# Graph attention layer: another order of instructions in the head and the last turns, and 12 gathered slots in place of 13 in eight of sixteen pairs of blocks

## The chip, the cores and the metric

The kernel runs on one core of a Trainium2 chip. The metric is the device time of one execution in microseconds (us), and the time of a version is the median of its runs. The profile shows one execution: its times are counted from the start of its span. PE is TensorE, DVE is VectorE, ACT is ScalarE, POOL is GpSimd and SP is SyncE; SP and POOL issue the transfers.

## The reference

One layer of a graph transformer on 4096 nodes of 128 values. `adj` is 4096 x 4096 of int32, symmetric with ones on its diagonal; a row has about five ones. Attention looks only at a node's neighbours.

```python
qkv = layer_norm(x, g1, be1) @ w_qkv
q, k, v = (qkv[:, 0], qkv[:, 1], qkv[:, 2])          # 8 heads of 16
scores = jnp.einsum('nhd,mhd->hnm', q, k) * SCALE
scores = jnp.where((adj != 0)[None, :, :], scores, -jnp.inf)
attn = jax.nn.softmax(scores, axis=-1)
out = jnp.einsum('hnm,mhd->nhd', attn, v).reshape(n, DIM)
x = x + out @ w_proj + b_proj
h2 = layer_norm(x, g2, be2)
ff = jax.nn.gelu(h2 @ w1 + b1) @ w2 + b2
return x + ff
```

## The kernel before

**What is done.** The 4096 rows are 32 blocks of 128 rows, in 16 pairs. The head computes q, k and v of all rows and stores k and v side by side in `kv_table` in HBM. All of `adj` has to be read, 2 MB a block. For each block `make_mask` (ACT, L657) squares the loaded rows into bf16, `find_keys` (PE) folds the 4096 columns eightfold into 512 sums that carry the column's number, and `search` (DVE, MAX8, L929) takes the eight largest as keys. `share` puts the keys of the two blocks of a pair side by side, `slot_numbers` (ACT, L664 to L669) makes row numbers of them (`idx`), and `gather` (POOL, L559) then fetches for each of T = 13 slots one row of `kv_table` for each partition, one indirect DMA a slot. The rows themselves (slots 0 and T + 1) come by `load_self` (SP). Two blocks have 8 keys each; the T slots overlap in the middle, so that 5 slots belong to the first block alone, 5 to the second alone, and 3 to whichever of the two has a key there. Rows that don't fit into this (more than 9 ones in a row, two columns that fold onto one, or too many in the pair of rows) are flagged.

**Turns.** A turn p handles pair p on DVE: `head_sums`, `shut_empty`, `maximum`, `less_maximum` make the scores of pair p out of products made a turn earlier; `products(p + 1)` (L1066 and L1076) waits for the gathers of the next pair; `weights(p)` waits for ACT's exponentials of pair p; `weigh(p)` (L1138) makes weighted values. PE sums them over the slots (`sum_block`, L1448), multiplies by `wproj` (`attention_out`, L1459 and L1465) and adds x; ACT keeps the results (`keep_sum`, `keep_x2`). Each group of four blocks then has its second layer norm (`moments`, `deviation`, `scale_rows`, `normalise`), transposes, and two products of the feed-forward part (`up` or `up_late`, gelu on ACT, `down`). The first 11 turns (SEARCHED) also search the blocks that are still to come: 2 in a turn, 3 in turns 3, 5, 7 and 9.

**The flagged rows.** After turn 10, DVE makes flags of all rows, PE counts them (`flag_sums`) and lists their numbers (`list_rows`), and POOL fetches their rows of `adj`, q and x into two virtual blocks V0 and V1, which hold up to 128 rows each. Their neighbours are found without folding (`v_keys` on PE, 16 MAX8 at L1247), their k and v are gathered with 17 and 9 slots, and they go through attention and feed-forward behind pair 15. Their results overwrite the ordinary ones at the very end (L599). Turns 11 to 15 and the virtual blocks are written out by hand for each engine.

**What sets the order.** Each engine runs its own instructions in the written order and waits at semaphores; nothing is scheduled by a planner. Buffers that tie engines together: `adj_sb` and `mask` hold two blocks each, so SP may load block b only when mask b - 2 is made; `slots` holds three pairs, so `gather(p)` and `load_self(p)` wait until `weigh(p - 3)` is done. In the head, the loads of blocks 0, 1, 3 and 4 go to `adj_sb` and the load of block 2 to `work`.

Of the kernel before, what the change touches and what calls it, by code (L numbers as in the profile page):

```python
# [50 lines left out]
T = 13  # L51
SHARED = 2 * KEEP - T
ALONE = T - KEEP
ENTRY = T + 2
RINGP = 3
B_ROW = T + 1 - KEEP
# [22 lines left out]
SOUGHT = blocks_sought()  # L79

# [22 lines left out]
def graph_layer(nc, x, adj, w_qkv, w_proj, b_proj, w1, b1, w2, b2, g1, be1, g2, be2, out, force_dense=False):  # L103
# [8 lines left out]
    with ctx:  # L112
# [253 lines left out]
        OLD_MOMENTS, OLD_SCALE, NEW_MOMENTS = range(2, 12, 2), range(3, 13, 2), (12, 14)  # L366
        FLAG_SUMS, FLAG_STEPS = 6, 15
# [52 lines left out]
        def _(sp):  # L420
# [56 lines left out]
            for p in range(NP):  # L477
                if 1 <= p < NP - 2:
                    load_self(p + 2)
# [29 lines left out]
        def _(pool):  # L509
# [53 lines left out]
            def gather(p):  # L563
# [4 lines left out]
                for s in range(T):  # L568
# [37 lines left out]
        def _(act):  # L606
# [53 lines left out]
            def slot_numbers(p):  # L660
# [31 lines left out]
            make_mask(2)  # L692
# [3 lines left out]
            keep_q_rows(1)  # L696
            make_mask(3)
# [104 lines left out]
            normalise(5)  # L802
            exponentials(13)
            keep_sum(12)
            keep_rows_T(5)
            keep_x2(12)
            keep_result(4)
# [4 lines left out]
            keep_x2(13)  # L812
            deviation(6)
            normalise(6)
            keep_result(5)
            keep_rows_T(6)

            exponentials(15)
            keep_sum(14)
            keep_x2(14)  # L820
            gelu_up(6, banks=LAST_UP)

            keep_sum(15)
            keep_x2(15)
            exponentials(V0)
# [866 lines left out]
```

## Time and profile before

| | us |
|---|---|
| median of 3 runs (414.61 to 416.83) | 414.73 |
| the profiled execution | 414.48 |
| its span | 412.6 |
| busy: PE, DVE, ACT, POOL | 291.4, 277.3, 246.7, 255.8 |
| DMA packets' time, SP's queue and POOL's queue, share of 16 engines' span | 53.5% and 20.0% |

The profiled execution's own time and its span differ by 1.9 us. No engine is busy for more than 71% of the span, so the time is set by who waits for whom, and that differs from stage to stage: a head up to about 52 us, a long stretch with searches up to about 280 us, and a tail without searches.

### The profile page before, as it was taken

How to read it: one execution, taken by the hardware profiler on the slowest of the kernel's cores; microseconds unless marked ns; L12 is line 12 of the kernel's file. 1: busy time of each engine (PE TensorE's matmuls, PEld its weight loads, DVE VectorE, ACT ScalarE, POOL GpSimd, SP SyncE). 2: the span in 40 equal slices, each digit the busy share in tenths (PEclk: the TensorE clock that was granted, in tenths of full speed). 3: DMA queues.
4: the chain of work that ended last, by engine and by line, in shares of the span. 5: the costliest groups of instructions: out<-in, count | busy, mean ns of one | idle time of the engine just before them, and what ended most of it. 6: DMA issues, size and time to landing. Idle time of an engine off the chain costs nothing.

```text
span 412.6 us, 5248 instructions
## 1 busy us (share of the span) xinstructions
PE 291.4 (71%) x1671; PEld 207.1 (50%) x1688; DVE 277.3 (67%) x572; ACT 246.7 (60%) x313; POOL 255.8 (62%) x283
## 2 busy tenths in 40 slices
PE   0988094436566678789969896885297879797980
PEld 0765063116345355558546664744274367677670
DVE  4895040819659767675948784886997996897650
ACT  1583494570755856997697879774038456543650
POOL 6220077777777775776777777777777777770001
PEclk9999687685998959989989998998589999999996
DMA  8989999796899798979999998993393424561010
GB/s 222 340 341 262 419 402 359 278 357 252 322 343 387 232 403 325 389 267 398 397 340 339 392 360 274 400 322 113 78 406 109 121 60 125 89 141 25 21 32 13
DMA packets 43838, 107.87 MB, mean 261 GB/s; under 512 B 10969, under 2 KB 33679, under 8 KB 39456
## 3 DMA queue, kind: packets, MB, share of 16 engines
q1 hardware_dynamic: 27552, 82.52, 53.5%
q0 software_dynamic: 11712, 24.77, 20.0%
q10 hardware_dynamic: 4544, 0.21, 0.8%
q8 instruction: 15, 0.25, 0.3%
q14 instruction: 15, 0.12, 0.1%
HBM read 109.47 MB, written 8.52 MB: 286 GB/s over the span
## 4 chain that ended last, share of the span: by engine, by line
PE 24%; DVE 18%; DMA 18%; issue 17%; POOL 13%; ACT 8%; POOLq 1%; SPq 0%; ACTq 0%; DVEq 0%
DMA adj_sb<-in_adj 12%; POOL slots L559 11%; PE ps L1448 6%; ACT mask L657 4%; DVE pv L1138 3%; DMA work<-in_adj 3%; PE ps L1387 3%; DMA slots<-kv_table,idx 3%; PE ps L1408 2%; PE ps L1508 2%; DVE sc L1083 2%; PE ps L1498 2%; DVE vcand L1247 2%; PE ps L1516 1%; DVE work L1076 1%
## 5 line engine op out<-in xcount | busy, mean ns | idle before, releaser
L559 POOL DMA_INDIRECT slots<-kv_table,idx x208 | 209.6, 1008 | 89.1 <-issue 83.1
L657 ACT ACTIVATE mask<-adj_sb 128x4096 bf16<-128x4096 int32 x31 | 111.9, 3609 | 16.6 <-DMA adj_sb<-in_adj 16.5
L1408 PE MATMUL ps<-mask,ident_w 128*128 128x512 bf16 x240 | 64.5, 414 | 40.8 <-ACT mask L657 34.6
L1448 PE MATMUL ps<-ident,pv 128*128 128x128 f32 x628 | 77.9, 286 | 16.8 <-DVE pv L1138 16.8
L1448 PEld LDWEIGHTS ps<-ident,pv 128*128 128x128 f32 x628 | 76.7, 202 | 21.7 <-issue 13.0
L1076 DVE TENSOR_TENSOR work<-slots,ps 128x2304 f32<-128x2304 f32 x16 | 40.9, 2554 | 49.7 <-DMA slots<-kv_table,idx 49.0
L1408 PEld LDWEIGHTS ps<-mask,ident_w 128*128 128x128 bf16 x256 | 25.2, 103 | 71.8 <-ACT mask L657 31.4
L1083 DVE TENSOR_REDUCE sc<-work 128x144 f32<-128x2304 f32 (+2 forms) x18 | 44.5, 2473 | 0.1
L1138 DVE TENSOR_TENSOR pv<-slots,ps 128x1152 f32<-128x1152 f32 x32 | 41.9, 1350 | 0.5
L1459 PE MATMUL ps<-xs,ident 128*128 128x256 f32 x32 | 11.6, 444 | 25.8 <-ACT oT L720 25.8
L559 POOL DMA_INDIRECT adj_sb<-kv_table,vidx x24 | 24.0, 1001 | 7.3 <-issue 7.3
L1498 PEld LDWEIGHTS ps<-w_sb,work 128*128 128x128 f32 x192 | 23.1, 194 | 4.3 <-issue 4.3
L929 DVE MAX8 keys<-ps 128x8 f32<-128x512 f32 x16 | 11.1, 696 | 19.4 <-PE ps L1413 19.4
L1498 PE MATMUL ps<-w_sb,work 128*128 128x128 f32 x192 | 23.1, 275 | 0.0
L929 DVE MAX8 other_keys<-ps 128x8 f32<-128x512 f32 x16 | 11.1, 692 | 16.8 <-PE ps L1413 16.8
L599 POOL DMA_INDIRECT out_rows<-xn,vrow x2 | 2.0, 996 | 31.6 <-DVE xn L1288 31.3
L715 ACT ACTIVATE ex<-sc 128x144 f32<-128x144 f32 (+2 forms) x18 | 5.7, 316 | 24.3 <-DVE sc L1109 24.3
L737 ACT ACTIVATE work<-ps,b_col 128x512 f32<-128x512 f32 (+1 forms) x32 | 18.9, 661 | 2.1 <-PE ps L1484 2.1
L1459 PEld LDWEIGHTS ps<-xs,ident 128*128 128x128 f32 x32 | 5.1, 196 | 28.8 <-ACT oT L720 28.8
L649 ACT ACTIVATE xnT<-ps,ln_cols 128x512 f32<-128x512 f32 (+1 forms) x9 | 6.8, 753 | 19.4 <-PE ps L1473 19.4
L1484 PE MATMUL ps<-xnT,w_sb 128*128 128x512 f32 x40 | 18.0, 592 | 0.0
L1387 PE MATMUL ps<-wqkv_sb,pv 128*128 128x256 f32 x64 | 17.1, 417 | 0.1
(188 smaller groups left out, 469.7 us busy)
## 6 DMA issues: line engine op xcount, KB each, us to landing
adj_sb<-in_adj SPq DMA_DIRECT2D x31, 2048.0 KB, 9.6
slots<-kv_table SPq DMA_DIRECT2D x16, 256.0 KB, 10.0
slots<-kv_table,idx POOLq DMA_INDIRECT x208
kv_table<-slots SPq DMA_DIRECT2D x3, 1024.0 KB, 6.1
xs<-in_x SPq DMA_DIRECT2D x4, 512.0 KB, 7.2
work<-in_adj SPq DMA_DIRECT2D x1, 2048.0 KB, 11.6
out_rows<-res SPq DMA_DIRECT2D x8, 256.0 KB, 4.2
q_table<-qs SPq DMA_DIRECT2D x1, 2048.0 KB, 18.2
```

The lines of the kernel that those rows point to most:

```text
L559: pool.indirect_dma_start(out=dst, out_offset=None, in_=table, in_offset=bass.IndirectOffsetOnAxis(ap=row.bitcast(U32), axis=0), bounds_ch ...
L657: act.activation(mask[:, j, :], place, ACT.Square, accum_out=degree[:, b:b + 1]).then_inc(s_mask, 1)
L737: act.activation(into[:, c, 0:w], ps[:, banks[c], 0:w], ACT.Gelu_apprx_tanh, bias=b1_col[:, c:c + 1]).then_inc(s_g, 1)
L929: dve.max(out=dst, in_=ps[:, KEYS + m % 2, :]).then_inc(s_cand, 1)
L1076: dve.tensor_tensor(out_rows_4, k_rows, q_rows, ALU.mult).then_inc(s_score, 1)
L1083: dve.tensor_reduce(sc[:, 0:n, :].rearrange("p s h -> p (s h)"), prod[:, 0:n, :].rearrange("p s (h e) -> p (s h) e", e=DH), axis=AX_X, op= ...
L1138: dve.tensor_tensor(pv[:, u % 2, s, :].rearrange("p s (h e) -> p s h e", e=DH), rows.rearrange("p s (h e) -> p s h e", e=DH), pr[:, s, :]. ...
L1387: last = pe.matmul(ps[:, bank + i // 2, 2 * D * (i % 2):2 * D * (i % 2 + 1)], rows[:, i * P:(i + 1) * P], wqkv_sb[:, D:3 * D], start=True, ...
L1408: pe.matmul(bank, ident_w[:, q, :], mask[:, b % 2, QW * q + SEG * i:QW * q + SEG * (i + 1)], start=(q == 0), stop=False)
L1448: last = pe.matmul(ps[:, ATT, P * i:P * (i + 1)], pv[:, u % 2, n * i + s, :], ident[:, :], start=(s == 0), stop=(s == n - 1))
L1484: pe.matmul(ps[:, UP_BANKS[c], 0:width * P], w1_sb[:, c * P:(c + 1) * P], xnT[:, 0, 0:width * P], start=True, stop=True).then_inc(s_u_ps, 1)
L1498: last = pe.matmul(bank, gT[:, c, i * P:(i + 1) * P], w2_sb[:, c, :], start=False, stop=(last_blocks and i == blocks[-1] and c == FC - 1))
```

## The change

Four parts, in the words of the code:

1. In pairs 8 to 15 the gather has 12 slots (`NARROW`), not 13: 4 of them belong to each block alone and 4 are shared. The waits for the gathers' semaphores count accordingly, and the flags know the two widths (one DVE instruction of 32 flags becomes two of half the size).
2. In ACT's head, `make_mask(2)` stands behind `slot_numbers(0)` and two `keep_q_rows`, not ahead of them.
3. In the tail, PE counts the flags ahead of `sum_block(10)`, not behind it; the feed-forward of group 3 is one piece behind `list_rows`; `up_late(4)` and `down(4)` come in turns 11 and 12, ahead of `v_keys`; `transpose_rows(5)` and `(6)` stand behind `attention_out`. ACT's order follows, and has one table load more.
4. On DVE, `moments` of groups 5 and 6 stand behind `weights` and `weigh` of turns 12 and 14, not ahead of them; `scale_rows(4)` stands behind the flags; `moments(7)` behind `weigh(V0)`; `products(V1)` ahead of `scale_rows(7)`. SP's two last `load_self` stand behind one store more.

```diff
-T = 13
-SHARED = 2 * KEEP - T
-ALONE = T - KEEP
-ENTRY = T + 2
+WIDE, NARROW, NARROW_FROM = 13, 12, 8
+SHARED_MOST = 2 * KEEP - NARROW
+ENTRY = WIDE + 2
+def slots_of(p):
+    return WIDE if p < NARROW_FROM else NARROW
+def alone(p):
+    return slots_of(p) - KEEP
+def shared(p):
+    return 2 * KEEP - slots_of(p)
+def gathers_upto(p):
+    return sum(slots_of(k) for k in range(p % RINGP, p + 1, RINGP))
...
-                for s in range(T):
+                for s in range(slots_of(p)):
                     gather_rows(entry(p)[:, 1 + s, :], kv_dram[:, :], idx[:, p, s:s + 1], s_gather[e])
...
-                    dve.wait_ge(s_gather[e], 16 * T * times)
+                    dve.wait_ge(s_gather[e], 16 * gathers_upto(u))
...
-        OLD_MOMENTS, OLD_SCALE, NEW_MOMENTS = range(2, 12, 2), range(3, 13, 2), (12, 14)
+        MOMENTS, SCALE_ROWS = range(2, NP, 2), (3, 5, 7, 9, 15)
...
@@ SP, after the loop over turns
+            store(3)
+            load_self(14)
+            store(4)
+            load_self(15)
             for g in range(5, NG):
                 store(g)
@@ ACT, head
-            make_mask(2)
             act.wait_ge(s_const, NCONST - 1)
             slot_numbers(0)
             keep_q_rows(0)
             keep_q_rows(1)
+            make_mask(2)
             make_mask(3)
@@ ACT, tail
-            for p in range(LISTED):
+            for p in range(SEARCHED):
                 turn(p)
+            gelu_up(3)
+            deviation(4)
+            slot_numbers(15)
+            normalise(4)
+            keep_sum(10)
+            keep_rows_T(4)
+            keep_x2(10)
+            exponentials(11)
+            keep_result(3)
+            gelu_up(4, banks=LAST_UP)
+            exponentials(12)
+            keep_sum(11)
+            keep_x2(11)
             make_v_mask(0)
+            keep_result(4)
             make_v_mask(1)
-            gelu_up(4)
             deviation(5)
...
@@ DVE, virtual blocks
             v_scores(V0)
+            weights(V0)
+            weigh(V0)
             dve.wait_ge(s_x2, NP)
             moments(7, group_rows(7))
-            weights(V0)
-            weigh(V0)
+            products(V1)
             scale_rows(7)
             normalise(7, group_rows(7))
-            v_scores(V1)
+            for each in (head_sums, shut_empty, maximum, less_maximum):
+                each(V1)
...
@@ PE, tail
+            flag_sums()
+            sum_block(10, 0)
+            sum_block(10, 1)
+            transpose_rows(4)
+            attention_out(10)
+            list_rows()
+            down(3, 3, range(G), True)
+            pe.wait_ge(s_vnum, 1)
+            up_late(4)
             sum_block(11, 0)
             sum_block(11, 1)
-            down(3, 3, range(2, G), True)
             attention_out(11)
-            up(4)
+            pe.wait_ge(s_res, 4)
+            down(4, 4, range(G), True)
             v_keys()
             sum_block(12, 0)
             sum_block(12, 1)
+            attention_out(12)
             transpose_rows(5)
-            attention_out(12)
-            down(4, 4, range(G), True)
             pe.wait_ge(s_cand, ALL_KEYS + VKEYS)
             up_late(5)
```

The rows of the program that follow name the line, the operation, what is written and read, and how often; the lines of the changed kernel have other numbers than those of the kernel before.

On ACT in the head, `work` holds block 2 of `adj`, and L664, L667 and L669 are `slot_numbers(0)`. Before:

```order
L630 ACTIVATE slots<-ps 128x1024
L690 DMA diag<-in_adj 128x32x1
L657 ACTIVATE mask,degree<-work 128x4096
L664 ACTIVATE idx<-keys,consts 128x2x5
L667 ACTIVATE idx<-shared_keys,consts 128x3
L669 ACTIVATE gap<-keys,consts 128x16
L636 ACTIVATE qs<-ps 128x512 x2
L657 ACTIVATE mask,degree<-adj_sb 128x4096
```

With the change:

```order
L652 ACTIVATE slots<-ps 128x1024
L712 DMA diag<-in_adj 128x32x1
L686 ACTIVATE idx<-keys,consts 128x2x5
L689 ACTIVATE idx<-shared_keys,consts 128x3
L691 ACTIVATE gap<-keys,consts 128x16
L658 ACTIVATE qs<-ps 128x512 x2
L679 ACTIVATE mask,degree<-work 128x4096
L679 ACTIVATE mask,degree<-adj_sb 128x4096
```

The mask of block 2 moved behind the slot numbers of pair 0 and two copies of q.

On PE behind the last search, `flags` are the counts' inputs, `ident,pv` with x18 is one pair's `sum_block`, and `row_numbers` is `list_rows`. Before:

```order
L1484 MATMUL ps<-xnT,w_sb 128x512 x4
L1448 MATMUL ps<-ident,pv 128x128 x18
L1553 MATMUL ps<-flags,before 128x64
L1554 MATMUL ps<-flags,ones 128x64
L1561 MATMUL ps<-row_numbers,mask 128x4 x32
L1459 MATMUL ps<-xs,ident 128x256
L1465 MATMUL ps<-wproj_sb,oT 128x128 x2
L1492 MATMUL ps<-b_rows,ident 128x512
L1493 MATMUL ps<-xs,ident 128x512
L1498 MATMUL ps<-w_sb,work 128x128 x8
L1473 MATMUL ps<-ident,xn 128x128 x4
L1448 MATMUL ps<-ident,pv 128x128 x18
```

With the change:

```order
L1521 MATMUL ps<-xnT,w_sb 128x512 x4
L1587 MATMUL ps<-flags,before 128x64
L1588 MATMUL ps<-flags,ones 128x64
L1485 MATMUL ps<-ident,pv 128x128 x18
L1510 MATMUL ps<-ident,xn 128x128 x4
L1496 MATMUL ps<-xs,ident 128x256
L1502 MATMUL ps<-wproj_sb,oT 128x128 x2
L1595 MATMUL ps<-row_numbers,mask 128x4 x32
L1529 MATMUL ps<-b_rows,ident 128x512
L1530 MATMUL ps<-xs,ident 128x512
L1535 MATMUL ps<-w_sb,work 128x128 x16
L1545 MATMUL ps<-xnT,w_sb 128x512 x4
```

The counts moved ahead of pair 10's sums, transposes and attention output ahead of the list, and the whole `down(3)` and `up_late(4)` stand ahead of pair 11's sums.

On DVE in turn 12, `stats` is the start of `moments(5)`, `den` of `weights(12)`, and `pv` is `weigh(12)`. Before:

```order
L1066 COPY ps<-qs 128x256
L1076 TENSOR_TENSOR work<-slots,ps 128x2304
L1011 BN_STATS stats<-xs 128x6 x4
...
L1024 SCALAR_TENSOR_TENSOR var<-var,half 128x4
L1117 TENSOR_REDUCE den<-ex 128x16
L1120 RECIPROCAL rden<-den 128x16
L1122 TENSOR_TENSOR ps<-ex,rden 128x144
L1138 TENSOR_TENSOR pv<-slots,ps 128x1152 x2
L1247 MAX vcand<-ps 128x8 x16
```

With the change:

```order
L1102 COPY ps<-qs 128x256
L1112 TENSOR_TENSOR work<-slots,ps 128x2304
L1153 TENSOR_REDUCE den<-ex 128x16
L1156 RECIPROCAL rden<-den 128x16
L1158 TENSOR_TENSOR ps<-ex,rden 128x144
L1175 TENSOR_TENSOR pv<-slots,ps 128x1152 x2
L1047 BN_STATS stats<-xs 128x6 x4
...
L1060 SCALAR_TENSOR_TENSOR var<-var,half 128x4
L1283 MAX vcand<-ps 128x8 x16
```

The layer norm's moments moved behind the weighted values; turn 14 has the same move.

## Rows read from the trace of the kernel before

**Rows 1.** Windows by stage: count of instructions in brackets, granted clock, DMA share, GB/s.

```profile
core 0: us, PE busy (x) PEld busy (x) DVE busy (x) ACT busy (x) POOL busy (x), PEclk, DMA share, GB/s
40.00:70.00 30.00, 13.13 (x78) 8.97 (x81) 6.32 (x10) 19.34 (x22) 13.79 (x14) 0.79 1.00 401
70.00:160.00 90.00, 55.23 (x276) 36.53 (x280) 59.41 (x91) 52.39 (x58) 66.75 (x68) 0.81 0.87 316
160.00:280.00 120.00, 100.32 (x565) 68.21 (x573) 86.39 (x163) 96.96 (x122) 90.18 (x91) 0.96 0.96 354
```

**Rows 2.** Waits, whole span: who waited for what, us in total, times, longest.

```profile
DVE work L1076 <- DMA slots<-kv_table,idx: 49.0, 11, 9.2
DVE stats L1011 <- ACT xs L729: 10.1, 4, 3.4
```

**Rows 3.** Timeline of POOL: start, duration, instruction, idle before it.

```profile
52.24 1.18 POOL L559 DMA_INDIRECT slots<-kv_table,idx  x1 [20.54 <-issue]
...
69.77 1.00 POOL L559 DMA_INDIRECT slots<-kv_table,idx  x1 [0.30 <-issue]
...
193.75 0.99 POOL L559 DMA_INDIRECT slots<-kv_table,idx  x1 [2.23 <-ACT idx L667]
...
371.23 1.00 POOL L559 DMA_INDIRECT adj_sb<-kv_table,vidx  x1 [0.30 <-issue]
```

**Rows 4.** Timelines of the head: DVE, SP and ACT.

```profile
39.01 0.16 DVE L947 TENSOR_TENSOR shared_keys<-keys,spare 128x3 f32<-128x3 f32 x1
...
41.79 1.57 SPq L433 DMA_DIRECT2D slots<-kv_table  x3
...
47.12 3.62 ACT L657 ACTIVATE mask<-work 128x4096 bf16<-128x4096 int32 x1 [12.72 <-DMA work<-in_adj]
...
57.02 3.62 ACT L657 ACTIVATE mask<-adj_sb 128x4096 bf16<-128x4096 int32 x1
...
60.64 0.29 ACT L664 ACTIVATE idx<-keys,consts 128x10 int32<-128x10 f32 x1
```

**Rows 5.** DMA summary: a gather of the virtual blocks, median us from issue to landing.

```profile
adj_sb<-kv_table,vidx POOLq DMA_INDIRECT x24, 3.6
```

**Rows 6.** Timeline of DVE from turn 10 to the end.

```profile
270.05 2.55 DVE L1076 TENSOR_TENSOR work<-slots,ps 128x2304 f32<-128x2304 f32 x1 [1.96 <-DMA slots<-kv_table,idx]
...
283.96 0.22 DVE L1200 COPY totals<-ps 128x64 f32<-128x64 f32 x1 [2.60 <-PE ps L1554]
...
293.18 2.55 DVE L1083 TENSOR_REDUCE sc<-work 128x144 f32<-128x2304 f32 x1
...
301.22 2.62 DVE L1138 TENSOR_TENSOR pv<-slots,ps 128x1152 f32<-128x1152 f32 x2
...
312.42 0.87 DVE L1011 BATCH_NORM_STATS2 stats<-xs 128x6 f32<-128x128 f32 x4 [1.96 <-ACT xs L729]
...
315.10 2.62 DVE L1138 TENSOR_TENSOR pv<-slots,ps 128x1152 f32<-128x1152 f32 x2
...
351.18 0.87 DVE L1011 BATCH_NORM_STATS2 stats<-xs 128x6 f32<-128x128 f32 x4 [3.38 <-ACT xs L729]
...
365.68 2.42 DVE L1076 TENSOR_TENSOR work<-adj_sb,ps 128x2176 f32<-128x2176 f32 x1
...
402.20 0.42 DVE L1288 TENSOR_TENSOR xn<-ps,xs 128x256 f32<-128x256 f32 x1 [1.31 <-PE ps L1516]
```

**Rows 7.** Timeline of ACT in turn 13: a table load and what follows it.

```profile
342.31 1.28 ACT L737 ACT_TABLE_LOAD   x1
343.60 2.42 ACT L737 ACTIVATE work<-ps,b_col 128x512 f32<-128x512 f32 x4
```

**Rows 8.** Timeline of PE: the sums of pair 0, `up_late(6)`, the sums of pair 15.

```profile
96.64 6.60 PE L1448 MATMUL ps<-ident,pv 128*128 128x128 f32 x36 [8.29 <-DVE pv L1138]
...
364.63 3.60 PE L1508 MATMUL ps<-xnT,w_sb 128*128 128x512 f32 x8
...
368.07 4.18 PE L1448 MATMUL ps<-ident,pv 128*128 128x128 f32 x36
```

More of the change, by code:

```diff
@@ L475, in _ @@
                 load_adj(b)
-            for p in range(NP):
-                if 1 <= p < NP - 2:
+            for p in range(SEARCHED + 1):
+                if p >= 1:
                     load_self(p + 2)
@@ L802, in _ @@
             normalise(5)
+            keep_sum(12)
             exponentials(13)
-            keep_sum(12)
+            keep_x2(12)
             keep_rows_T(5)
-            keep_x2(12)
-            keep_result(4)
             gelu_up(5, banks=LAST_UP)
@@ L812, in _ @@
             keep_x2(13)
+            keep_result(5)
             deviation(6)
+            keep_sum(14)
+            exponentials(15)
+            keep_x2(14)
             normalise(6)
-            keep_result(5)
             keep_rows_T(6)
-            exponentials(15)
-            keep_sum(14)
-            keep_x2(14)
             gelu_up(6, banks=LAST_UP)
+            exponentials(V0)
             keep_sum(15)
             keep_x2(15)
-            exponentials(V0)
             deviation(7)
@@ L941, in share @@
                 dve.wait_ge(s_found, 3 * p + 1)
-                mine, theirs = keys[:, p, ALONE:KEEP], keys[:, p, KEEP:KEEP + SHARED]
-                dve.scalar_tensor_tensor(out=spare[:, j, :], in0=mine, scalar=HIT, in1=theirs,
+                mine, theirs = keys[:, p, alone(p):KEEP], keys[:, p, KEEP:KEEP + shared(p)]
+                both = spare[:, j, 0:shared(p)]
+                dve.scalar_tensor_tensor(out=both, in0=mine, scalar=HIT, in1=theirs,
                                          op0=ALU.is_lt, op1=ALU.mult).then_inc(s_found, 1)
@@ L1069, in products @@
                 if u < NP:
-                    k_rows = view(entry(u), 0, [[2 * D * B_ROW, 2], [2 * D, W], [1, D]])
+                    k_rows = view(entry(u), 0, [[2 * D * (alone(u) + 1), 2], [2 * D, W], [1, D]])
                 else:
@@ L1133, in weigh @@
                     if u < NP:
-                        rows = entry(u)[:, B_ROW * i:B_ROW * i + n, D:2 * D]
+                        first = (alone(u) + 1) * i
+                        rows = entry(u)[:, first:first + n, D:2 * D]
                     else:
@@ L1191, in _ @@
                                           op0=ALU.min, op1=ALU.add))
-            link(dve.scalar_tensor_tensor(out=others[:, :, 1], in0=crowd[:, :], scalar=T + 2.5, in1=others[:, :, 1],
-                                          op0=ALU.is_gt, op1=ALU.max))
+            for first, after, most in ((0, NARROW_FROM, WIDE), (NARROW_FROM, NP, NARROW)):
+                link(dve.scalar_tensor_tensor(out=others[:, first:after, 1], in0=crowd[:, first:after],
+                                              scalar=most + 2.5, in1=others[:, first:after, 1],
+                                              op0=ALU.is_gt, op1=ALU.max))
             link(dve.tensor_scalar(over, degree[:, :], W + 0.5, None, ALU.is_gt))
@@ L1197, in _ @@
             assert flagged[0] == 2 + FLAG_SUMS
+            scale_rows(4)
             dve.wait_ge(s_flag_ps, 1)
@@ L1268, in _ @@
             scale_rows(5)
-            turn(13)
-            turn(14)
-            scale_rows(6)
-            turn(15)
+            for p in range(LISTED, NP):
+                turn(p)
             def v_scores(u):
@@ L1327, in _ @@
             assert vs[0] == 17
+            dve.wait_ge(s_x2, NP + 2)
+            moments(LN_V, v_rows, 2)
+            scale_rows(LN_V)
+            normalise(LN_V, v_rows, 2)
+            finish(7, OWN, blocks_of(xs, 7), res[:, :, :], 2)
+            add_b2(LN_V, xs[:, NB:NB + 2, :], 2)
             dve.wait_ge(s_vcheck_ps, 1)
@@ L1525, in turn @@
                     sum_block(p - 1, 1)
-                if p == SEARCHED:
-                    flag_sums()
-                    list_rows()
                 if even:
```

41 lines of the change are left out of this document (15 added, 26 removed).

## The prediction

> **What bounds the kernel now.** I read the windows by stage first, then the waits, then the timelines of POOL, DVE and ACT at the places that the change touches.
>
> Three stages follow each other. From 40 to 70 us the DMA engines are full: share 1.00 at 401 GB/s, with `adj` blocks 2 to 5, stores of k and v and the first gathers [rows 1]. From 70 to 160 the share is 0.87 and the rate 316 GB/s, so there is room; here DVE waits for gathers. Its 11 waits at L1076 sum to 49.0 us and are the longest of its waits [rows 2]. POOL issues a gather every 1.30 us (1.00 busy, 0.30 between) and does so almost without a break from 52.24 to 371.23 [rows 3]. A pair costs 13 x 1.30 = 16.9 us, and until pair 6 nothing else holds it up. So this stage hangs on when POOL begins. From 160 to 280 the share is 0.96 at 354 GB/s: the loop is `adj` load, mask, keys, slot numbers, gather, DVE, and the mask that frees the next load. POOL waits there too, 2.23 us for the slot numbers of pair 8 [rows 3]. In the tail DMA is no limit. DVE waits for PE's counts of the flags (2.60), for `keep_x2` ahead of the moments of groups 5 and 6 (1.96 and 3.38) [rows 6]; the four waits of this last kind sum to 10.1 [rows 2].
>
> **The head.** The first gather starts at 52.24 [rows 3] because its `idx` stands behind the mask of block 2, whose load lands at 47.12 [rows 4]. The keys of pair 0 are ready at 39.01 + 0.16 = 39.2. POOL also needs the stores of k and v; SP, which waits for the same semaphore, gets past it at 41.79 [rows 4]. Before, `idx` was done at 51.2 (47.12 + 3.62 for the mask, its short read of the sum, and two conversions of 0.2 to 0.3) and the first gather started 1.0 us later. With the same step it starts at 42.8, 9.4 us earlier.
> Not all of this is kept. Pair 1's slot numbers come at 60.64, behind the mask of block 4, which starts at 57.02 when its load lands [rows 4]. That load now shares full DMA engines [rows 1] with about 7 more gathers. A gather moves 128 rows of 1 KB, 131 KB; 7 of them are 0.92 MB, 2.3 us at 401 GB/s, and I allow 3. So `idx` of pair 1 comes at 63 to 64, and its first gather at 64.3 in place of 69.77 [rows 3]: 5.5 us. POOL is free by then (42.8 + 17.4 = 60.2), so it no longer decides at this place. From there on pairs follow at 16.9 us as before, and there is DMA room for it (0.87). The bounds: 9.4 if the loads give nothing away, 1 if the DMA engines give all of it back. I take 5.5, since only pair 1's wait is seen to shrink it.
>
> **Twelve slots.** Eight gathers less: 8 x 1.30 = 10.4 us of POOL. But POOL has to wait for slot numbers at pair 8 already, and later gathers wait for `weigh(p - 3)`, so I don't count POOL's time. What counts up to the last search is DMA: some 5 of these 8 gathers belong to pairs 8 to 12, which are issued by then; 0.66 MB at 354 GB/s are 1.8 us. Bounds: 0 (hidden) and 5 x 1.3 = 6.5. I take 1.8. DVE's instructions keep their size (W = 9 rows a block in either case). The flag instruction that becomes two costs DVE some 0.2 us, in a gap that PE's counts set anyway. More rows are flagged: from the reference's `adj` I count 189 before and 218 now, 106 of them with more than 9 ones. The virtual blocks hold 256, and 128 of the latter, and cost the same at either count.
>
> **The tail**, taken relative to the flags, so that a shift by what comes ahead is left out.
> (a) Counts: before, `flag_sums` stood behind pair 10's 36 matmuls (4.18 us at full clock [rows 8]) and DVE got the totals at 283.96. Now only the flags themselves (281.6) and `scale_rows(4)`, which waits for ACT's deviation (281.7), stand ahead: totals at 282.3, a gain of 1.65.
> (b) Turn 11 loses `scale_rows(4)`, 0.36. `weigh(11)`, before at 301.22 to 303.8, ends at 301.8: -2.0.
> (c) Turn 12: the wait of 1.96 ahead of the moments goes, since `weigh` comes first. The weighted values of pair 12 come 5.5 us earlier than 315.10; the moments end at 313.8 and the 16 MAX8 start there: -3.8. PE and ACT have to keep up: `down(3)` begins at 290.1 behind the list, and with 3.4 us at half clock and 5 at full clock ends at 298.5. `up_late(4)` ends at 302, just as pair 11's values are there. The two big masks (3.6 us each) come at 308.2 and 313.9, and `v_keys` starts at 313.2.
> (d) Turn 14: the wait of 3.38 goes in the same way; turn 15 then waits about 1.5 us for ACT's exponentials (a table load and `keep_sum(14)` are ahead of them). DVE would reach `products(V0)` at 358.9, before 365.68: -6.8.
> (e) POOL sets the last limit. `gather(14)` needs `weigh(11)`, 301.8. From there 12 + 12 + 17 gathers at 1.30 are 53.5 us, with 0.9 to start and 3.6 to land [rows 5]: 359.8. So `products(V0)` start at about 360, -5.7. Behind it the new order also puts V1's products and the attention of V0 closer together: `moments(7)` no longer waits 2.65 (part of the 10.1). Walking the chain on with the old durations (PE's two `down_late`, each 3.6, `weigh(V1)`, the last `down_late`), the last `finish`, before at 402.20, starts at 395.4: **-6.8**. What follows it, 10.4 us of stores, stays.
> Bounds of the tail: -2 (only the counts and `scale_rows` pay) and -9.5.
>
> ACT gets one table load more in the tail, at the exponentials of pair 12. A load takes 1.28 us, and the next instruction starts 0.01 us behind its end [rows 7]. It falls into ACT's wait for DVE's scores of turn 12 (302.9 to 305.5), so it costs nothing; if that cover were gone it would cost 1.28. The Trainium skill, "ScalarE: Activation LUTs", section "What ACT_TABLE_LOAD costs", puts a switch at about 2.66 us with its drain; by that the additional load would outlast its cover slightly, and an exposed one would take 2.66 from the gain. The rows, which show no drain behind the load, decide.
>
> Sum: 5.5 + 1.8 + 6.8 = 14.1 us, from 414.48, the profiled execution's own time, 400.4. The median of before is 0.25 above that execution, so **400.6**.
>
> **The rivals.**
> B, the DMA engines take the head's gain back. For it: share 1.00 from 40 to 70 and 0.96 from 160 to 280 [rows 1]; bytes moved earlier are no bytes saved. Against it: 0.87 in between, 90 us x 0.13 = 11.7 us of room. Then 1 + 1.8 + 6.8 = 9.6 and a time of 405. The Trainium skill, "DMA: Bandwidth & Descriptors", section "Queues, rings and completion order", says that each DMA engine alternates between queues with work by packets, which would let early gathers slow the loads of `adj` beside them; the time it gives is this one.
> C, a new wait in the tail: PE or ACT, whose queues are denser now, are late at `v_keys` or at an exponential, or POOL's 53.5 us chain is later than I put it. The tail then gives 2 to 3: 405. For it: everything in (e) is within 1 us of a tie.
> D, no change: the loop of `adj` runs at its own pace whatever the head does, and the tail only exchanges waits: 413 to 416.
> E, slower. PE falls to half clock in the tail. Pair 0's 36 matmuls took 6.60 us in a stage with a granted clock of 0.81, pair 15's 4.18 at full clock [rows 1, 8]. Two turns have two such sums (8.4), two attention outputs (2.6), an `up_late` (3.60 [rows 8]) and a `down` (about as much, and 2 for its two start-up products): 20 us of PE, as much as DVE needs for two turns (three instructions of 2.5 to 2.6 us and some 2.5 us of small ones in each). At half clock PE needs 40. Two turns at half clock use up the 14 us and give 400.4 + 20 = 420; it decides from about one and a half turns on. For it: PE idles while the list is made. Against it: the change closes gaps on PE.
>
> **How the numbers follow.** Forecast A 0.62, B 0.15, C 0.12, D 0.06, E 0.03, and 0.02 for faster than all that (9.4 in the head and 6.5 for the slots). A alone spans 395.5 to 404.5. The range takes in B and C: 395.5 to 407. A measurement of this kernel can tell 0.5%, 2.1 us, from no change. Faster 0.91, same 0.06, slower 0.03.
>
> **What would show it.** First gather near 42.8; pair 1's near 64; 200 gathers into `slots`. DVE's waits at L1112 fall by a few us, `products(11)` starts about 7 us earlier than at 270.05 [rows 6]. DVE's totals follow the flags within 1 us; no wait ahead of the moments of groups 5 and 6; 16 MAX8 without gaps; POOL without a break from pair 14 to V1. Wrong it would be with a longer landing of `adj` blocks 2 to 8, a first gather that still waits, or PE's clock below 1 behind 300 us.

## The result, and the profile after

The changed kernel takes 402.81 us (median of 4 runs, 402.52 to 404.26). The kernel before took 415.78 beside it (4 runs, 414.61 to 420.77). The ratio is 0.9673, with a 95% interval of 0.9588 to 0.9758. Here and below a median is of all executions, and a ratio is of the means without executions more than 1.5% above the fastest of their kernel. The forecast was 400.6 with 395.5 to 407: side and range held, and the likeliest time was 2.2 us too low. Of these, 1.05 belong to the kernel before (415.78 beside the changed kernel, 414.73 in the forecast) and 1.1 to the change, which gave 13.0 us by the medians where 14.1 were forecast. The profiled execution took 402.79 us with a span of 401.0; before it was 414.48 and 412.6.

POOL after, the first gather of several pairs (start, duration, what is written and read, and in brackets the idle time ahead of it and what ended it):

```profile
42.04 1.18 POOL L581 DMA_INDIRECT slots<-kv_table,idx  x1 [10.73 <-DMA kv_table<-slots]
...
62.92 0.99 POOL L581 DMA_INDIRECT slots<-kv_table,idx  x1 [4.05 <-ACT idx L689]
...
152.78 1.00 POOL L581 DMA_INDIRECT slots<-kv_table,idx  x1 [5.08 <-ACT idx L689]
...
189.26 1.00 POOL L581 DMA_INDIRECT slots<-kv_table,idx  x1 [2.53 <-ACT idx L689]
...
298.08 1.00 POOL L581 DMA_INDIRECT slots<-kv_table,idx  x1 [2.88 <-issue]
```

These are pairs 0, 1, 6, 8 and 14. Against [rows 3] pair 0 begins 10.2 us earlier and pair 1 6.85 (62.92 for 69.77). Pair 8, at 189.26 for 193.75, has only 4.5 left of it: POOL waits 5.08 us for the slot numbers of pair 6, and again at pair 8. The windows of the same stretches as in [rows 1] show nothing freed: the DMA engines are as full as before.

```profile
40.00:70.00 30.00, 13.81 (x78) 9.19 (x78) 5.93 (x9) 17.54 (x16) 18.72 (x19) 0.80 1.02 405
70.00:160.00 90.00, 61.24 (x297) 38.05 (x298) 63.68 (x97) 54.65 (x64) 65.13 (x66) 0.80 0.90 334
```

DVE after, at the places of [rows 6]: `products(11)`, the first flag instruction, `scale_rows(4)`, the totals, `weigh(11)`, `weigh(12)`, `weigh(14)`, `products(V0)`, the last `finish`.

```profile
263.91 2.56 DVE L1112 TENSOR_TENSOR work<-slots,ps 128x2304 f32<-128x2304 f32 x1
...
273.66 0.19 DVE L1222 TENSOR_SCALAR flags<-keys 128x32 f32<-128x32 f32 x1
...
277.62 0.18 DVE L1066 RECIPROCAL rstd<-rstd 128x4 f32<-128x4 f32 x1 [2.50 <-ACT rstd L665]
...
277.92 0.22 DVE L1236 COPY totals<-ps 128x64 f32<-128x64 f32 x1
...
294.66 2.62 DVE L1175 TENSOR_TENSOR pv<-slots,ps 128x1152 f32<-128x1152 f32 x2
...
304.90 2.62 DVE L1175 TENSOR_TENSOR pv<-slots,ps 128x1152 f32<-128x1152 f32 x2
...
340.20 2.62 DVE L1175 TENSOR_TENSOR pv<-slots,ps 128x1152 f32<-128x1152 f32 x2
...
356.55 2.42 DVE L1112 TENSOR_TENSOR work<-adj_sb,ps 128x2176 f32<-128x2176 f32 x1 [3.24 <-DMA adj_sb<-kv_table,vidx]
...
390.92 0.42 DVE L1322 TENSOR_TENSOR xn<-ps,xs 128x256 f32<-128x256 f32 x1 [2.73 <-PE ps L1553]
```

The gain grows along these rows: 6.1 us at `products(11)`, 6.2 at the flags (273.66, before 279.85), 6.0 at the totals, 6.6 at `weigh(11)`, 10.2 at `weigh(12)` (before 315.10), 9.1 at `products(V0)`, 11.3 at the last `finish`. The waits of 1.96 and 3.38 us ahead of the moments are gone. Two waits are new: 2.50 at `scale_rows(4)` and 3.24 for POOL's gathers at `products(V0)`. These differences, each read from one execution on either side, also carry what executions of one kernel scatter by; the execution traced for before took 414.48, where its medians in the rounds below are 416.5 to 417.1.

PE after, ahead of the virtual block:

```profile
351.23 0.86 PE L1510 MATMUL ps<-ident,xn 128*128 128x128 f32 x4 [2.30 <-ACT xn L773]
352.96 6.37 PE L1545 MATMUL ps<-xnT,w_sb 128*128 128x512 f32 x8 [0.87 <-ACT xnT L671]
...
372.17 0.60 PE L1510 MATMUL ps<-ident,xn 128*128 128x128 f32 x4
```

and the windows of that stretch (columns as in [rows 1]: the clock is the third number from the end):

```profile
344.00:352.00 8.00, 5.23 (x40) 4.49 (x38) 6.62 (x14) 5.23 (x10) 6.17 (x7) 0.97 0.74 113
353.00:359.00 6.00, 6.00 (x8) 2.60 (x9) 2.73 (x3) 3.10 (x4) 4.68 (x5) 0.55 0.67 128
359.00:364.00 5.00, 4.53 (x38) 4.17 (x37) 4.41 (x8) 2.85 (x5) 3.31 (x4) 1.00 0.36 98
```

`up_late(6)` took 6.37 us; before it took 3.60 [rows 8]. PE had been idle 2.30 and 0.87 us ahead of it, and its clock was granted at 0.55, near the lower of its two levels (1.2 of 2.4 GHz). Rival E had two turns at that level; it came for one `up_late`, which the forecast's sum had at full clock.

### The profile page after: what moved, and what is told of

It reads as the page before. It is cut to its first block, busy times and chain, and to the rows that moved or that the text cites. A ratio compares the mean times of both kernels' runs of the same rounds, so it can differ in the third digit from the quotient of the medians.

```text
span 401.0 us, 5252 instructions
## 1 busy us (share of the span) xinstructions
PE 299.3 (75%) x1688; PEld 209.5 (52%) x1688; DVE 276.5 (69%) x573; ACT 248.7 (62%) x314; POOL 247.6 (62%) x275
## 4 chain that ended last, share of the span: by engine, by line
DMA 22%; DVE 20%; PE 19%; issue 15%; ACT 14%; POOL 7%; SPq 1%; POOLq 0%; ACTq 0%; DVEq 0%
DMA adj_sb<-in_adj 17%; POOL slots L581 6%; ACT mask L679 6%; PE ps L1485 4%; DMA slots<-kv_table,idx 3%; DVE work L1112 3%; DVE sc L1119 3%; DVE pv L1175 2%; PE ps L1553 2%; PE ps L1445 2%; PE ps L1545 2%; PE ps L1424 2%; ACT work L759 2%; DVE xn L939 2%; DVE vcand L1283 2%
## 5 line engine op out<-in xcount | busy, mean ns | idle before, releaser
L581 POOL DMA_INDIRECT slots<-kv_table,idx x200 | 201.3, 1007 | 88.7 <-issue 65.7
L1445 PE MATMUL ps<-mask,ident_w 128*128 128x512 bf16 x256 | 70.3, 425 | 36.6 <-ACT mask L679 35.8
L1485 PE MATMUL ps<-ident,pv 128*128 128x128 f32 x628 | 77.0, 284 | 10.1 <-DVE pv L1175 10.1
L1485 PEld LDWEIGHTS ps<-ident,pv 128*128 128x128 f32 x628 | 75.5, 200 | 15.2 <-issue 15.1
L1496 PE MATMUL ps<-xs,ident 128*128 128x256 f32 x32 | 12.7, 481 | 20.7 <-ACT oT L742 20.7
L1535 PEld LDWEIGHTS ps<-w_sb,work 128*128 128x128 f32 x192 | 25.2, 209 | 4.8 <-issue 4.8
L1535 PE MATMUL ps<-w_sb,work 128*128 128x128 f32 x192 | 24.9, 289 | 0.0
L1545 PE MATMUL ps<-xnT,w_sb 128*128 128x512 f32 (+1 forms) x40 | 19.3, 633 | 2.8 <-ACT xnT L671 1.5
L1424 PE MATMUL ps<-wqkv_sb,pv 128*128 128x256 f32 x64 | 16.0, 397 | 0.1
```

Source lines behind the costliest of these rows:

```text
L581: pool.indirect_dma_start(out=dst, out_offset=None, in_=table, in_offset=bass.IndirectOffsetOnAxis(ap=row.bitcast(U32), axis=0), bounds_ch ...
L1424: last = pe.matmul(ps[:, bank + i // 2, 2 * D * (i % 2):2 * D * (i % 2 + 1)], rows[:, i * P:(i + 1) * P], wqkv_sb[:, D:3 * D], start=True, ...
L1445: pe.matmul(bank, ident_w[:, q, :], mask[:, b % 2, QW * q + SEG * i:QW * q + SEG * (i + 1)], start=(q == 0), stop=False)
L1485: last = pe.matmul(ps[:, ATT, P * i:P * (i + 1)], pv[:, u % 2, n * i + s, :], ident[:, :], start=(s == 0), stop=(s == n - 1))
L1535: last = pe.matmul(bank, gT[:, c, i * P:(i + 1) * P], w2_sb[:, c, :], start=False, stop=(last_blocks and i == blocks[-1] and c == FC - 1))
L1545: pe.matmul(ps[:, LAST_UP[c], 0:width * P], w1_sb[:, c * P:(c + 1) * P], xnT[:, 0, 0:width * P], start=True, stop=True).then_inc(s_u_ps, 1)
```

## The experiments

All times are medians. "Before" is the kernel before on the same chip and in the same rounds: 416.9 us for the first four kernels (23 runs), 417.06 for the second four (11), 416.51 for the last four (23). The 402.81 of the changed kernel, and its ratio of 0.9673, are those of the result; it was not run again in these rounds.

| kernel | runs | us | ratio to before, 95% interval |
|---|---|---|---|
| head_only | 6 | 411.23 | 0.9855, 0.9802 to 0.9908 |
| slots_only | 12 | 416.1 | 0.9997, 0.9964 to 1.003 |
| tail_only | 12 | 412.54 | 0.9898, 0.9861 to 0.9935 |
| all_but_slots | 6 | 407.04 | 0.9796, 0.9751 to 0.9842 |
| scale4_later | 6 | 402.05 | 0.9641, 0.9592 to 0.9689 |
| narrow_all | 6 | 400.74 | 0.9608, 0.9558 to 0.9658 |
| eleven_last | 6 | 402.85 | 0.9679, 0.962 to 0.9738 |
| no_head | 6 | 409.12 | 0.9807, 0.9755 to 0.9859 |
| counts_only | 12 | 415.21 | 0.998, 0.9939 to 1.0021 |
| no_tail | 12 | 412.76 | 0.9913, 0.9873 to 0.9953 |
| best_cold | 6 | 401.53 | 0.966, 0.9609 to 0.9712 |
| best_warm | 6 | 399.29 | 0.9618, 0.9573 to 0.9664 |

Differences under some 2 us between kernels of different rows are within what executions of one kernel scatter.

**The head alone.** The kernel before with this, which is all of the head's part:

```diff
-            make_mask(2)
             act.wait_ge(s_const, NCONST - 1)
             slot_numbers(0)
             keep_q_rows(0)
             keep_q_rows(1)
+            make_mask(2)
```

> The kernel before with the head's part alone: make_mask(2) behind slot_numbers(0) and two keep_q_rows. Theory 1 (what the head gains is carried through the loop of adjacency loads to the end): the first gather near 42, pair 1's near 63, pair 8's 4 to 5 us earlier than 193.75, time 4 to 5 us below the kernel before. Rival (the full DMA engines take the gain back by the last search): pair 8's gathers less than 2 us earlier, time within 1.5 us of before.

It gave 1.45% by the ratio, 6.0 us, one more than theory 1 had. Pair 8's first gather starts at 187.13, 6.6 us earlier. **The head taken back** out of the changed kernel, the same diff the other way:

> The changed kernel with the mask of block 2 back ahead of the slot numbers of pair 0. Theory 1 (the head's shift of the whole loop is carried to the end whatever the tail is; 4.6 us of it are left at the search's end in the changed kernel's trace): 4.5 to 6 us slower, 407 to 409. Theory 2 (with narrow slots the loads of adj pace the loop and absorb an earlier start): under 2 us slower, 403 to 405.

It cost 6.3 us by the medians (409.12 for 402.81), 5.6 by the ratios. The two intervals just touch, 0.9588 to 0.9758 and 0.9755 to 0.9859. So the head is worth about 6 us in either setting, and rival B is out. In the trace of head_only the mask of block 31 starts at 263.61, before at 270.08:

```profile
263.61 3.62 ACT L657 ACTIVATE mask<-adj_sb 128x4096 bf16<-128x4096 int32 x1 [1.56 <-DMA adj_sb<-in_adj]
```

The ends of these two traces are only 2.1 us apart (the last `finish` at 400.12 and 402.20). DVE waits 4.25 us for the counts of the flags, before 2.60, and PE's sums of V0, behind an idle time of 2.09 us in both, take 5.7 us at a granted clock of 0.66 to 0.75, before 4.0 at 1.00. So the 6.0 us rest on the medians and ratios of many executions, and not on this pair of traces.

**The slots alone**, the kernel before with the first part of the diff (`WIDE, NARROW, NARROW_FROM` and what counts by them):

> The kernel before with 12 slots in pairs 8 to 15 alone. Theory 1 (the 8 gathers count only as DMA bytes up to the last search): 1 to 2 us below the kernel before. Rival 1 (POOL's time counts): 4 us or more below. Rival 2 (hidden while the old order of the tail waits elsewhere): no difference, within 0.8 us.

Nothing. The trace shows two reasons. The gathers land earlier, and DVE's wait ahead of the products of pair 10 falls from 7.15 us to 1.58, but the masks don't come earlier: that of block 27, in the stretch of the narrow pairs, still waits for its load. Before, and with the narrow slots:

```profile
239.36 3.62 ACT L657 ACTIVATE mask<-adj_sb 128x4096 bf16<-128x4096 int32 x1 [3.65 <-DMA adj_sb<-in_adj]
```
```profile
241.84 3.62 ACT L675 ACTIVATE mask<-adj_sb 128x4096 bf16<-128x4096 int32 x1 [4.69 <-DMA adj_sb<-in_adj]
```

The second reason is in the old tail. What DVE saves in the last turns of the search it waits for at PE's counts. Counted from the mask of block 31 (270.08 and 272.87), `products(11)` start 3.1 us earlier with the narrow slots, but the totals come after 13.9 us in both kernels, since the wait for the counts is 4.74 and not 2.60:

```profile
286.76 0.23 DVE L1222 COPY totals<-ps 128x64 f32<-128x64 f32 x1 [4.74 <-PE ps L1576]
```

And `products(V0)` waits for no gather in either kernel, so the two gathers that POOL saves behind `weigh(11)` are hidden.

**The tail alone**, the changed kernel with `NARROW = 13` and the old head:

> The changed kernel with the old head and 13 slots everywhere, so the order of the last turns alone. Theory 1 (the waits ahead of the moments are gone, POOL's chain from weigh(11) to the virtual block sets the limit): with 13 + 13 + 17 gathers that chain is 2.6 us longer than with 12 slots, so the tail gains about 3 us and not 5 to 6, and products of V0 wait 5 to 6 us for the gathers. Rival (POOL's chain isn't the limit): 5 to 6 us below the kernel before.

It gave 1.0% by the ratio, 4.2 us, between the 3 of theory 1 and the 5 to 6 of the rival. The wait at `products(V0)`, 5.16 us, is the one that theory 1 named. **All but the slots**, the changed kernel with this:

```diff
-WIDE, NARROW, NARROW_FROM = 13, 12, 8
+WIDE, NARROW, NARROW_FROM = 13, 13, 8
```

> The changed kernel with 13 slots everywhere. Theory 1: it loses the bytes (1 to 2 us) and the 2.6 us in POOL's chain of the tail, so 3.5 to 4.5 us above the changed kernel, near 406.5 to 407. Rival (slots count by bytes alone): 1 to 2 us above the changed kernel, near 404.5.

407.04: on top of the other two parts the slots are worth 4.2 us by the medians, 5.1 by the ratios. Two rows of all_but_slots show where, at `products(11)` and at `products(V0)`:

```profile
266.73 2.55 DVE L1112 TENSOR_TENSOR work<-slots,ps 128x2304 f32<-128x2304 f32 x1 [3.78 <-DMA slots<-kv_table,idx]
...
360.84 2.42 DVE L1112 TENSOR_TENSOR work<-adj_sb,ps 128x2176 f32<-128x2176 f32 x1 [5.33 <-DMA adj_sb<-kv_table,vidx]
```

With 12 slots the first of these waits is gone and the second is 3.24. The steps in that kernel's trace come 2.8 and 4.3 us earlier. It is POOL's own time that shortens the first: the last gather of pair 11 starts at 255.72 in all_but_slots and at 250.53 in the changed kernel, 5.2 us or four gathers earlier, while the masks of block 31 start 0.5 apart (266.44 and 265.91).

**The new tail taken back** (the kernel before with the changed head and the 12 slots):

> The kernel before with the changed head and the 12 slots in pairs 8 to 15, and the tail as before. Theory 1 (with the old tail DVE's own chain of turns sets the virtual block, so POOL's shorter chain has nothing to give; the loads of adj pace the search's last part, so neither there): as head_only, 410 to 412; the new tail is then worth 7.5 to 9 us on top of it. Theory 2 (slots save DMA time that an earlier loop can use, 1.8 us and more): 407.5 to 409.

412.76, against 411.23 with the head alone: with the old tail the slots again give nothing. The new tail on top is worth 10 us. Without the slots it is worth 4.2, alone as on top of the head (411.23 to 407.04; 2.5 by the ratios). So tail and slots belong together, in two places. With the old tail, what the slots save by `products(11)` ends in the wait for the counts; with the new one 2.2 us of it are left at the totals (280.14 and 277.92). And the new tail puts POOL's chain behind `weigh(11)` on the path, where two gathers less bring the other 2.1 by `products(V0)`.

**scale_rows(4) later**, a test of the new wait of 2.50:

```diff
-            scale_rows(4)
             dve.wait_ge(s_flag_ps, 1)
             link(dve.tensor_copy(totals[:, :], ps[:, SUMS, 2 * NB:4 * NB]))
...
             assert flagged[0] == 2 + FLAG_STEPS, flagged[0]
+            scale_rows(4)
```

> The changed kernel with scale_rows(4) of DVE moved from ahead of the copy of the totals to behind the making of the places; nothing left out. In the changed kernel DVE's next step behind the flags is this scale_rows(4), and it waits 2.50 us for ACT's deviation, up to 277.62; PE's counts were done at 275.8. Theory 1 (that wait is what holds the list, the list holds turn 11, and weigh(11) holds POOL's chain up to the virtual block): totals at 276 in place of 277.92, weigh(11) and the virtual block 1.5 to 1.9 us earlier, time 401 against 402.8. Theory 2 (the list is not on the path, since ACT's normalise(4), PE's transposes and up_late(4) behind scale_rows(4) come later and hold turn 11 or v_keys as much): no change, or up to 1 us more.

```profile
278.10 0.22 DVE L1235 COPY totals<-ps 128x64 f32<-128x64 f32 x1 [0.86 <-PE ps L1588]
...
294.97 2.62 DVE L1175 TENSOR_TENSOR pv<-slots,ps 128x1152 f32<-128x1152 f32 x2
```

The mask of block 31 started at 268.23 in this execution and at 265.91 in that of the changed kernel. Counted from it, the totals come after 9.9 us in place of 12.0, and `weigh(11)` after 26.7 in place of 28.8: 2 us gained at the place, as theory 1 has it. The time fell by 0.8 only, less than can be told from none.

**The counts alone**, the kernel before with PE's sums of pair 10 behind the counts:

```diff
+                if p == SEARCHED:
+                    flag_sums()
                 if p >= 1:
                     sum_block(p - 1, 0)
                     sum_block(p - 1, 1)
                 if p == SEARCHED:
-                    flag_sums()
                     list_rows()
```

> The kernel before with one step of the change alone: on PE flag_sums stands ahead of sum_block(10) and not behind it. In the kernel before scale_rows(4) comes later on DVE, so DVE's next step behind the flags is the copy of the totals; it started at 283.96, having waited 2.60 us for the counts, and PE could begin them at 281.6. Theory 1 (the prediction's step (a): the list is on the path): totals within 1 us of the flags, 1.5 to 2 us earlier, time 1.5 to 2 us under before, 415 to 415.5 where before is at 417. Theory 2 (the list has slack, since turn 11 and group 4 on ACT and PE hold what follows): no change, or up to 0.7 us more for the later sum of pair 10.

```profile
282.38 0.22 DVE L1200 COPY totals<-ps 128x64 f32<-128x64 f32 x1 [0.82 <-PE ps L1555]
...
299.42 2.62 DVE L1138 TENSOR_TENSOR pv<-slots,ps 128x1152 f32<-128x1152 f32 x2
...
366.12 2.42 DVE L1076 TENSOR_TENSOR work<-adj_sb,ps 128x2176 f32<-128x2176 f32 x1 [2.57 <-DMA adj_sb<-kv_table,vidx]
```

The totals come 1.6 us earlier than in [rows 6] and `weigh(11)` 1.8, with the last mask at the same time (269.98). `products(V0)` start no earlier, for POOL begins the gathers of pair 14 at 305.21, before at 304.65. 1.3 us less is between the two theories, and the interval takes in no change.

**Twelve slots everywhere** (`NARROW_FROM = 0`):

> The changed kernel with 12 gathered slots in all sixteen pairs, eight gathers less than it has (192); 246 flagged rows in place of 218, of 256 that fit. Theory 1 (what the prediction said of the stretch from 70 to 160 us: POOL's gathers pace it and the DMA engines have room): pairs 1 to 5 save 1.3 us each; part of it ends in pair 6's wait for its slot numbers, 5.08 us in the changed kernel, but DVE, and by it ACT's masks, follow the gathers there; 3 to 6 us earlier at pair 6, and after it as much as the loads of adj let through: time 397 to 400. Theory 2 (the loop is paced by the loads of adj and the masks of ACT, as slots_only suggests, whose masks were not earlier than before's): pair 6 starts where it did within 1 us, POOL only waits longer, time 402 to 403.

400.74, 2.1 under the changed kernel by the medians and 2.7 by the ratios, whose intervals overlap. Pairs 6 and 8 in its trace:

```profile
147.93 1.00 POOL L581 DMA_INDIRECT slots<-kv_table,idx  x1 [4.16 <-ACT idx L689]
...
185.69 1.00 POOL L581 DMA_INDIRECT slots<-kv_table,idx  x1 [2.56 <-ACT idx L689]
```

Pair 6 starts 4.9 us earlier, so up to 150 us POOL does set the pace. Pair 8 has 3.6 of it, the mask of block 31 3.5 (262.36), the totals 1.9 (276.05). Theory 1 is right on the mechanism, and the stretch behind it gives more than half back.

**Eleven slots in pairs 14 and 15:**

> The changed kernel with 11 gathered slots in pairs 14 and 15, two gathers less (230 flagged rows). Theory 1 (POOL's unbroken chain from weigh(11) to the virtual block sets the end; slots pay there and not by their bytes in the loop): products(V0) start 2.6 us earlier, its wait of 3.24 us falls to about 0.7; time 400.3. Theory 2 (slots pay by DMA traffic in the loop up to 280 us, as the prediction's 1.8 us had it): the two pairs are gathered where DMA has room, no change, 402.5 to 403.

402.85, no change, yet not for the reason of theory 2. The wait at `products(V0)` fell to 0.99, and counted from the totals it starts 1.9 us earlier (76.7 for 78.6). The last `finish` gained 0.8 of that:

```profile
354.49 2.42 DVE L1113 TENSOR_TENSOR work<-adj_sb,ps 128x2176 f32<-128x2176 f32 x1 [0.99 <-DMA adj_sb<-kv_table,vidx]
...
374.57 0.28 DVE L1154 TENSOR_REDUCE den<-ex 128x8 f32<-128x72 f32 x1 [1.82 <-ACT ex L738]
...
389.93 0.42 DVE L1324 TENSOR_TENSOR xn<-ps,xs 128x256 f32<-128x256 f32 x1 [2.73 <-PE ps L1555]
```

At V1 DVE waits for ACT's exponentials, and these stand behind PE's chain that begins with `up_late(6)`. From the start of `up_late(6)` to the last `finish` it is 37.96 us in the changed kernel and 36.98 here. The difference, 0.98, is that of `up_late(6)` itself (6.37 and 5.40). In these two executions PE sets the end, and not POOL. POOL's part gave less than its time, too: the last gather of V0 starts 2.85 us earlier (347.65 for 350.50), and `products(V0)` 2.06.

**The best of both, and PE kept busy.** best_cold has 12 slots from pair 3 on, 11 in pairs 14 and 15, and `scale_rows(4)` later. best_warm is the same with six matmuls on PE whose results nobody reads:

```diff
             attention_out(14)
+            pe.wait_ge(s_g, FC * 6)
+            for _ in range(4):
+                pe.matmul(ps[:, LAST_UP[0], 0:FF], ident[:, :], w1_sb[:, :], start=True, stop=True)
             transpose_rows(6)
+            for _ in range(2):
+                pe.matmul(ps[:, LAST_UP[0], 0:FF], ident[:, :], w1_sb[:, :], start=True, stop=True)
             up_late(6)
```

> The changed kernel with 12 slots from pair 3 on, 11 in pairs 14 and 15 (247 flagged rows), and scale_rows(4) behind the making of the places. Each of the three moved its place in the trace (pair 6 by 4.9 us, the virtual block's products by 1.9 to 2.3), and the time by 2.1, 0 and 0.8. Theory 1 (behind 353 us PE is the limit: up_late(6) starts cold at 352.95 and the end follows 37 to 38 us behind its start, whatever POOL does): the gain is that of the earlier start of turn 11, 2 from the loop and 2 from scale_rows(4), and eleven slots add nothing: 398 to 399.5. Theory 2 (POOL's chain still sets the end): all three add up, 396 to 397.5.

> As best_cold, with six matmuls of 128x512 on PE whose results nobody reads, four in its idle time ahead of transpose_rows(6) and two ahead of up_late(6); nothing is left out. Theory 1 (up_late(6) took 6.37 us in the changed kernel, and 5.40 with eleven slots, against 3.60 before, since PE's clock was granted at about half after idle times of 2.30 and 0.87 us, and PE's chain from there sets the end): up_late(6) takes 3.6 to 4 us and the time is 1.5 to 2.5 us under best_cold's. Theory 2 (the gap is no cause, or the end hangs on POOL and DVE): the same time as best_cold within 0.7 us, or more if the six delay the real ones.

best_cold took 401.53, and missed what either theory gave it; best_warm 399.29 (397.4 to 400.08, against 399.17 to 403.38), 2.2 us less, though the intervals of their ratios overlap, and the fastest median of the study. PE in best_cold, and then in best_warm:

```profile
353.62 6.26 PE L1547 MATMUL ps<-xnT,w_sb 128*128 128x512 f32 x8 [0.87 <-ACT xnT L672]
```
```profile
344.89 3.60 PE L1652 MATMUL ps<-w_sb,ident 128*128 128x512 f32 x8
348.32 0.60 PE L1512 MATMUL ps<-ident,xn 128*128 128x128 f32 x4
348.76 1.88 PE L1655 MATMUL ps<-w_sb,ident 128*128 128x512 f32 x4
350.48 3.60 PE L1547 MATMUL ps<-xnT,w_sb 128*128 128x512 f32 x8
```

The windows of the `up_late(6)` of each have the clock at 0.60 and at 1.00:

```profile
354.00:360.00 6.00, 6.00 (x11) 2.47 (x11) 3.22 (x2) 3.01 (x5) 4.62 (x5) 0.60 0.51 158
```
```profile
350.50:354.00 3.50, 3.50 (x10) 1.59 (x9) 2.14 (x1) 2.61 (x4) 2.87 (x3) 1.00 0.58 186
```

From its start to the last `finish` it is 37.8 us cold and 35.2 warm, 2.66 less for an `up_late(6)` that is 2.66 shorter. But the six matmuls also put off its start: from `attention_out(14)` (its products with `wproj` at 348.87 and 344.44) to `up_late(6)` it is 4.75 us cold and 6.04 warm. Net, the last `finish` comes 1.4 us earlier behind `attention_out(14)`, and that part of the gap is shown. The rest of what separates the two executions lies ahead of the six matmuls, where their programs are the same: 3.2 us at the last mask (266.89 and 263.71), and 1.2 more by `weigh(11)`. So how much of the 2.2 us between the medians is the clock's stays open; the traces have 1.4.

## Why the prediction was right, point by point

**Head, forecast 5.5.** Measured 6.0 alone and 6.3 in the whole. The first gather came at 42.04 for a forecast of 42.8, pair 1's at 62.92 for 64.3: what the loads lost to the earlier gathers, put at 3 us, was nearer 1 (the mask of block 4 at 58.01, before 57.02). The step that was too simple is "from there on pairs follow at 16.9 us as before": 6.9 us were gained up to pair 4, and 4.6 are left at pair 6, where the slot numbers are waited for. The DMA engines' room from 70 to 160, on which rival B was rejected, was there.

**Twelve slots, forecast 1.8 by fewer bytes.** This step had the wrong mechanism. The bytes gave nothing that shows: the masks of slots_only and of the whole change are not earlier than those of their partners by more than executions scatter. The 4.2 us came from two waits of DVE for landed gathers, that of pair 11 (3.78 us, gone) and that of V0 (5.33 to 3.24). The forecast had the second in its tail, as the 12 + 12 of step (e), so by its sums the slots should have brought 1.8 + 2.6 = 4.4. POOL's time up to pair 12, which it set aside ("I don't count POOL's time"), is what brought the first part: four gathers less by pair 11, and 2.2 us at the totals. The size held, half the mechanism did, and that a false term of 1.8 stood where 2.2 were found is luck.

**Tail (a), counts, 1.65.** This step failed: the totals came 4.26 us behind the first flag, before 4.11. PE's counts were done (275.44 + 0.39), but `scale_rows(4)` stood ahead of the totals and waited 2.50 for ACT's deviation. The forecast had named the wait and let it end 1.9 us behind the start of the flags; it ended 4.0 behind. The deviation came at a fixed distance behind the last mask (11.6 us in the forecast, 11.7 measured), and that mask came 4.2 us earlier (265.91 for 270.08), while DVE's own chain up to the flags came 6.2 earlier. A shift by what comes ahead was "left out" as one number, and it was two. With `scale_rows(4)` moved, or in the kernel before without it, the totals follow the flags within 1 us (waits of 0.86 and 0.82), and turn 11 gains the 1.6 to 2 us of the forecast. That this also shortens the whole is not shown: the times fell by 0.8 and 1.3 us, which can't be told from none.

**Tail (b) to (d).** `weigh(11)` gained 0.4 behind the flags, not 2.0, by the same cause. The moments of groups 5 and 6 no longer wait, `weigh(12)` gained 3.6 more than `weigh(11)` (forecast 3.5), and PE and ACT kept up, with the table load at 296.89 hidden behind a wait for DVE's scores. The 16 MAX8 had gaps of 0.2 us in all.

**Tail (e), POOL's chain.** From the end of `weigh(11)`, 297.28, to `products(V0)` it was 59.3 us; the forecast was 0.9 + 53.5 + 3.6 = 58.0 (41 x 1.30 is 53.3, a slip of 0.2). Start and gathers took what they were put at, 0.8 and 53.4, and the term that was too small is the landing: DVE starts 5.05 us behind the end of V0's last gather, 3.6 in the forecast. The gain there was 9.1, where the forecast adds up to 13.0 (5.5 + 1.8 + 5.7): 1.1 lost before the flags, 1.65 at the counts, 1.3 in POOL's chain. Behind V0 it gained 2.2 where 1.1 was forecast, even with a cold `up_late(6)`.

**The rivals.** B and D are refuted by head_only and no_head. C, a new wait in the tail, is what happened in part: the two waits of 2.50 and 3.24. E happened in small: 2.8 us of a slower clock in one `up_late`, a sign that the prediction had named ("PE's clock below 1 behind 300 us"). The end saw 0.6 of it: the last `finish` starts 34.4 us behind `products(V0)` in the changed kernel, and 33.7 to 33.8 in tail_only, all_but_slots and best_warm, where V0 comes late or `up_late(6)` is short.

**What stays open.** The parts as measured, head alone 6.0, tail alone 4.2, slots on top 4.2, add up to 14.4, and the forecast had 14.1. This is weak support, since the tail and the slots are not worth the same alone and together; the 13.0 of the medians and the 11.3 of the two traces differ from it by no more than before scatters (412.2 to 423.5 over all its runs). Why best_cold did not get the 2.1 us of narrow_all is only half explained. The next section has a late mask; and the last gather of V0 started 2.1 us earlier than in the changed kernel (348.39 for 350.50), but `products(V0)` did not (356.75 for 356.55), so its landing took 2.3 us longer. What held it was not looked into.

## What to carry to other kernels

A part that shows nothing alone can be worth a per cent in company: here fewer gathers paid only once no other wait hid them, so undo parts of the whole as well as trying each alone. When an instruction is moved ahead of another, look up what releases it and ask how far that chain moves, not how far its neighbours do. Wherever PE idles on the path ahead of a long group of matmuls, read the granted clock behind the gap before the gap itself is costed.

## What the runs showed of the hardware that was not expected

Idle times of PE of some 2 us were often, but not always, followed by about half clock. In all traces of kernels with the new tail but best_warm, `up_late(6)` took 5.2 to 6.4 us behind idle times of 2.30 and 0.87, and 3.6 in those with the old tail. But in the kernel before PE idles 2.48 us ahead of the transposes at 358.50, and the clock stays at 1.00 behind it:

```profile
358.50 0.66 PE L1473 MATMUL ps<-ident,xn 128*128 128x128 f32 x4 [2.48 <-ACT xn L751]
```

The sums of V0, behind the same 2.09 us of idle time, had the clock at 1.00 in the kernel before and at 0.66 to 0.75 in head_only. So the idle time ahead does not settle it alone.

In the loop the same is seen at one place, the second search ahead of the mask of block 20. PE in best_cold, and then in best_warm, whose program is the same there:

```profile
181.20 3.50 PE L1447 MATMUL ps<-mask,ident_w 128*128 128x512 bf16 x8 [2.09 <-DVE other_keys L965]
```
```profile
178.65 1.89 PE L1447 MATMUL ps<-mask,ident_w 128*128 128x512 bf16 x8
```

In best_cold DVE's gathers had landed later (products at 173.99 for 171.44), PE idled 2.09 us for the bank that DVE still read, its clock was granted at 0.52 in the next 3.3 us, and the mask that stands behind this work on ACT came at 186.19 for 181.96. So 2.5 us of a late gather became 4.2 us of a late mask. counts_only has it too: 2.21 us idle, 2.89 us for these eight matmuls at a clock of 0.63, and 12.2 us from the products of pair 6 to that mask, as in best_cold. In eleven of the other twelve traces the idle time there is at most 1.39 us, the eight take 1.89, and it is 10.5 to 11.2 us to the mask; in no_tail it is 4.05 us idle, 2.57 and 11.9. No kernel was made to test it.
